# Eight places for gathered rows, gathers released five ahead of their transposing events, in a pairwise-interaction tower

### What is the reference?

```python
e = jnp.stack([tbl_0[ids[:, 0]], ..., tbl_31[ids[:, 31]]], axis=1)   # 1024 x 32 x 64
p = e[:, ROW]                                # the 496 pairs of fields
q = e[:, COL]
kp = jnp.einsum('bpj,ipj->bpi', p, kernel)
z = jnp.sum(kp * q, axis=-1)                 # 1024 x 496
h = jnp.concatenate([z, dense_ctx], axis=1)  # 1024 x 512
h = jnp.maximum(h @ W_top1 + b_top1, 0.0)    # 512
h = jnp.maximum(h @ W_top2 + b_top2, 0.0)    # 256
y = h @ W_top3
```

### Which lines change?

`raw` gets 8 places instead of 4, and as many semaphores `raw_in`. The list of releases is built with a lead of its own, `RAW_LEAD = 5`, where it was the number of places, 4. The order and number of all gathers, transposes, products and sums stay.

```diff
-RAW_RING = 4
+RAW_RING = 8
+
+RAW_LEAD = 5
...
-    out = [0, 0] + [len(LOOKUP) - 1] * (RAW_RING - 2)
-    for r in range(RAW_RING, len(GATHER)):
-        e = EVENT_OF[r - RAW_RING]
+    out = [0, 0] + [len(LOOKUP) - 1] * (RAW_LEAD - 2)
+    for r in range(RAW_LEAD, len(GATHER)):
+        e = EVENT_OF[r - RAW_LEAD]
         if TRANSPOSE_AT[e] >= EVEN_FROM:
             e = max(e, out[-1] + 1)
             if TRANSPOSE_AT[e] - TRANSPOSE_AT[e - 1] < EVEN:
                 e += 1
         out.append(e)
+    assert all(e >= EVENT_OF[r - RAW_RING] for r, e in enumerate(out) if r >= RAW_RING)
     return out
```

### What did one profiled run look like?

The page is one execution under the profiler, slowest core; times in us unless marked ns, Lnnn a source line. Parts: engine busy times, 40 slices in busy tenths (PEclk is TensorE's granted clock), DMA queues, the critical chain, the costliest instruction groups (busy, mean ns, idle before and its releaser), DMA issues.

```text
span 449.6 us, 10124 instructions
## 1 busy us (share of the span) xinstructions
PE 431.2 (96%) x4308; PEld 287.6 (64%) x4308; DVE 300.7 (67%) x300; ACT 70.9 (16%) x154; POOL 232.1 (52%) x249
## 2 busy tenths in 40 slices
PE   9979999999999999999999999999688889999997
PEld 6646677666666666676667777766465657764442
DVE  4757777777877778877888777777557668870000
ACT  1212011011211111112111011112011010101122
POOL 4677777777666666664666666645445540000000
PEclk9989999999999999999999999999989999999999
DMA  8544354441111111111111111111501100000000
GB/s 244 156 132 130 91 168 123 120 109 28 33 38 25 34 25 25 36 22 28 36 25 34 25 24 35 25 31 25 167 16 34 19 19 7 8 1 1 0 1 0
DMA packets 16513, 23.62 MB, mean 53 GB/s; under 512 B 5778, under 2 KB 9618, under 8 KB 16340
## 3 DMA queue, kind: packets, MB, share of 16 engines
q1 hardware_dynamic: 8080, 14.72, 10.9%
q0 software_dynamic: 7808, 8.01, 9.2%
q10 hardware_dynamic: 580, 0.23, 0.2%
HBM read 20.85 MB, written 0.00 MB: 46 GB/s over the span
## 4 chain that ended last, share of the span: by engine, by line
PE 85%; POOL 6%; DMA 5%; issue 3%; POOLq 0%; ACT 0%
PE kp L591 44%; PE z_ps L608 22%; PE kp L629 6%; POOL raw L418 6%; DMA raw<-in_tbl,ids_sb 5%; PE tr_ps L575 5%; PE kp L635 3%; PE tr_ps L565 2%; PE kp L550 1%; PE z_ps L565 1%; PE kp L642 0%; POOLq L260 0%; ACT prod L480 0%; POOL z_sb L408 0%; POOLq L721 0%
## 5 line engine op out<-in xcount | busy, mean ns | idle before, releaser
L528 DVE TENSOR_TENSOR prod<-kp,pair 128x1024 f32<-128x1024 f32 x224 | 260.2, 1218 | 95.9 <-PE kp L591 95.9
L418 POOL DMA_INDIRECT raw<-in_tbl,ids_sb x244 | 231.6, 949 | 135.5 <-PE tr_ps L575 67.6
L591 PE MATMUL kp<-pair,k_sb 64*128 64x256 f32 x1984 | 236.7, 387 | 0.0
L591 PEld LDWEIGHTS kp<-pair,k_sb 64*128 64x128 f32 x1984 | 186.9, 189 | 35.8 <-issue 7.8
L608 PE MATMUL z_ps<-prod,ones_sel 128*32 128x256 f32 x1984 | 120.3, 382 | 0.0
L608 PEld LDWEIGHTS z_ps<-prod,ones_sel 128*32 128x32 f32 x1984 | 58.0, 109 | 53.2 <-DVE prod L528 13.9
L436 ACT ACTIVATE pair<-tr_ps 128x256 f32<-128x256 f32 x63 | 24.1, 383 | 246.3 <-PE tr_ps L575 235.7
L575 PE MATMUL tr_ps<-ident,raw 128*128 128x128 f32 x122 | 26.6, 300 | 14.4 <-DMA raw<-in_tbl,ids_sb 14.4
L575 PEld LDWEIGHTS tr_ps<-ident,raw 128*128 128x128 f32 x122 | 12.3, 141 | 39.2 <-issue 39.2
L538 DVE TENSOR_TENSOR prod<-kp,pair 128x512 f32<-128x512 f32 x48 | 30.0, 681 | 0.0
L629 PE MATMUL kp<-z_sb,k_sb 128*128 128x512 f32 x64 | 28.0, 595 | 0.0
(11 more groups left out here) (15 smaller groups left out, 20.2 us busy)
## 6 DMA issues: line engine op xcount, KB each, us to landing
k_sb<-in_kd SPq DMA_DIRECT2D x14, 512.0 KB, 3.9
raw<-in_tbl,ids_sb POOLq DMA_INDIRECT x244
pair<-pair SPq DMA_DIRECT2D x32, 64.0 KB, 2.3
k_sb<-in_small SPq DMA_DIRECT2D x6, 256.0 KB, 6.1
k_sb<-in_w SPq DMA_DIRECT2D x1, 1024.0 KB, 5.1
hot_ids_sb<-in_hot_ids SPq DMA_DIRECT2D x3, 256.0 KB, 5.9
k_sb<-in_kd SPq DMA_DIRECT2D x3, 256.0 KB, 4.9
z_sb<-in_dense SPq DMA_DIRECT2D x1, 512.0 KB, 3.9
```

The source lines that it names most:

```text
L418: nc.gpsimd.indirect_dma_start(raw[:, r % RAW_RING, i, n, :], None, tables[f], bass.IndirectOffsetOnAxis(ap=ids_sb[:, 2 * b + i, f:f + 1], ...
L528: nc.vector.tensor_tensor(prod[:, u % PROD_RING, :, :].rearrange("p q (i n) -> p (q i) n", i=UNIT_SLOTS), kp[u % KP_RING][:, :, :].rearran ...
L591: last = nc.tensor.matmul(kp[u % KP_RING][:, q, i * WIDTH:(i + 1) * WIDTH], k_sb[rows, x, :], pair[rows, group_place(st, owner // 2), :], ...
```

### How long did it take before?

| | |
|---|---|
| time, median of 3 runs | 452.27 us (451.02 to 452.44) |
| profiled execution, its own time | 451.39 us |
| its span in the profile | 449.6 us |
| TensorE matmul (PE) busy | 431.2 us, 96% |
| TensorE weight load (PEld) busy | 287.6 us, 64% |
| VectorE (DVE) busy | 300.7 us, 67% |
| GpSimd (POOL) busy | 232.1 us, 52% |
| ScalarE (ACT) busy | 70.9 us, 16% |

### What was predicted before the run?

TensorE was taken to set the pace, without gaps except waits for rows in the last stage. 11.2 us of waits and 1.4 of slow matmuls sum to 12.6; 452.3 - 12.6 = 439.7, stated as 440.0 us, range 437.5 to 443.5.

### Did it help?

The edit saved 3.0% of the run time.

The changed kernel takes 438.37 us, median of 8 runs (437.45 to 438.87), beside 451.63 us for the kernel before in 8 runs of the same comparison (451.02 to 453.1). The ratio is 0.9701, with a 95% interval of 0.9687 to 0.9715: 13.3 us faster.

What follows compares the result with a forecast made beforehand.

Steps and rivals of the forecast that it cites:

- the wait of 3.75 us: At 327 us, behind the load of the dense layers' weights: TensorE's longest wait, to be covered by one period more, 5.9 us.
- nine steps of the last stage: Last stage: TensorE waited for gathered rows before the transposes of eight of nine events, 11.2 us in all.
- The wait for rows near the start: From 40 to 60 us: waits of about 3 us were to stay, since more places don't make the gathers faster.
- the 17 gathers: From 40 to 60 us: GpSimd issues them one each 1.18 us, without waiting for a release; no gain there.
- three short steps: At events 21, 37 and 53 of TRANSPOSE_AT: each pushes every later release back by one event for good.
- 11.2 of waits: Last stage: TensorE's waits for gathered rows before transposes, all covered by one period more; 11.2 us taken out.
- 1.4 of slow matmuls: Behind the longest wait, at 327 us: 32 records took 5.15 us instead of 3.73; 1.4 us taken out.
- The way to slower: First 100 us: earlier gathers collide with weight loads, TensorE waits four times for 3.75 us, 454.7 us; slower had chance 0.02.

### Why one event ahead is too little: the loop in the trace of before

The timeline of POOL in the kernel before, from 310 to 322 us, shows the gather that the transposes at 310.53 us release, and the first DMA of the next one, behind the transposes at 317.44 us:

```profile
311.21 0.94 POOL L418 DMA_INDIRECT raw<-in_tbl,ids_sb  x1 [2.27 <-PE tr_ps L575]
312.46 0.94 POOL L418 DMA_INDIRECT raw<-in_tbl,ids_sb  x1 [0.30 <-issue]
313.71 0.94 POOL L418 DMA_INDIRECT raw<-in_tbl,ids_sb  x1 [0.30 <-issue]
314.95 0.95 POOL L418 DMA_INDIRECT raw<-in_tbl,ids_sb  x1 [0.30 <-issue]
318.12 0.94 POOL L418 DMA_INDIRECT raw<-in_tbl,ids_sb  x1 [2.22 <-PE tr_ps L575]
```

The first DMA begins 0.68 us after the start of the transposes that release it (311.21 - 310.53), the fourth 3.74 us later (314.95 - 311.21), and the next transposes 2.49 us after that (317.44 - 314.95). Together that is 6.91 us, while TensorE has 5.89 us of work in a step. Where a gather is released by the event just before its own, this loop sets the pace, and each step loses 1.02 us.

### The experiments

All are the kernel before with one edit. Two theories stood against each other. By the late-release theory the last nine gathers (52 to 60) were asked for one event before use, and the gain is the event more that they got. By the other, the eight places bring it, by more gathers in flight or by the layout. Side rivals were the load of the dense weights and the earlier gathers.

### The places alone

```diff
-RAW_RING = 4
+RAW_RING = 8
+RAW_LEAD = 4
...
-    out = [0, 0] + [len(LOOKUP) - 1] * (RAW_RING - 2)
-    for r in range(RAW_RING, len(GATHER)):
-        e = EVENT_OF[r - RAW_RING]
+    out = [0, 0] + [len(LOOKUP) - 1] * (RAW_LEAD - 2)
+    for r in range(RAW_LEAD, len(GATHER)):
+        e = EVENT_OF[r - RAW_LEAD]
```

> The kernel before with eight places in raw, but every release as before (lead 4). If the late releases cost the time (late-release theory): no change, 451.6 us, within 0.3%, and TensorE still waits about 11.2 us for rows in the last stage. If the places themselves bring the gain (rival: more gathers may be in flight, or another layout of the buffer and more semaphores): 438 to 440 us.

Measured: 450.76 us beside 450.84, ratio 0.9996 (0.9984 to 1.0009). The groups on PE from 300 to 375 us still show the waits of the transposes:

```profile
L576 PE MATMUL tr_ps<-ident,raw 128*128 128x128 f32 x20 | 4.1, 289 | 10.2 <-DMA raw<-in_tbl,ids_sb 10.2
```

Places without earlier releases are worth nothing. The rival falls.

### The last nine releases alone, with four places

```diff
         out.append(e)
+    out = [e - (r >= 52) for r, e in enumerate(out)]
     return out
```

> The kernel before, still with four places; only gathers 52 to 60, those of the last nine events, are released one event earlier (by event r+1 in place of r+2). Late-release theory: the whole gain, 438.4 us (451.6 - 13.2), no wait of TensorE for rows after 300 us. Rival, the places: 451.6 us. Rival, that the earlier gathers of the first three stages share in the gain: something between, above 440 us.

Measured: 437.81 us beside 450.84, ratio 0.9713 (0.9695 to 0.9732): 13.0 us, the same as the whole change within the intervals. The same group on PE, 300 to 375 us:

```profile
L576 PE MATMUL tr_ps<-ident,raw 128*128 128x128 f32 x20 | 4.4, 300 | 0.0
```

Nine numbers in the list hold all of the gain. Neither the four more places nor the earlier release of the first 52 gathers has a share that can be seen.

### The dense weights loaded behind the gathers

```diff
-                if st == LAST and s == W_SLOTS:
+                if st == LAST and s == 80:
```

> The kernel before with one thing moved: the load of the dense layers' weights is issued before unit 226 in place of unit 198, behind the last transposes; nothing is left out. If each of the last nine events waits about 1.0 us by the late release alone and the weights add only to one (late-release theory): the wait of 3.75 us falls to about 1.0 and the slow matmuls behind it go, 2.75 + 1.6 = 4.4 us, so 447.3 us; eight waits of 0.9 to 1.1 us stay and perhaps a ninth. If the load of the weights is what puts the last stage behind (rival: memory traffic): about 438 to 440 us.

Measured: 448.36 us beside 450.84, ratio 0.9949 (0.9932 to 0.9966): 2.5 us less, where 4.4 were expected. The timeline of PE, at the transposes and the products that were slow before:

```profile
310.99 0.41 PE L575 MATMUL tr_ps<-ident,raw 128*128 128x128 f32 x2 [0.99 <-DMA raw<-in_tbl,ids_sb]
...
317.85 0.41 PE L575 MATMUL tr_ps<-ident,raw 128*128 128x128 f32 x2 [0.93 <-DMA raw<-in_tbl,ids_sb]
...
325.01 0.41 PE L575 MATMUL tr_ps<-ident,raw 128*128 128x128 f32 x2 [1.24 <-DMA raw<-in_tbl,ids_sb]
325.35 3.72 PE L591 MATMUL kp<-pair,k_sb 64*128 64x256 f32 x32
...
331.96 0.41 PE L575 MATMUL tr_ps<-ident,raw 128*128 128x128 f32 x2 [1.02 <-DMA raw<-in_tbl,ids_sb]
```

The long wait of 3.75 us is 1.24 here and the products behind it are back at 3.72 us, so both were the doing of the weights' load on top of a late release. But now all nine events wait, 9.1 us in all: the event behind the long wait had found its rows ready before, since the slow matmuls gave them the time, and now waits 1.02. From event 54 to event 63 this execution took 62.48 us (366.52 - 304.04), 3.66 less than before and 0.7 less than expected: the ninth wait and the 0.24 us more of the third event took back 1.3, and the other waits were 0.6 shorter. The rest, to the 2.5 us of the timed runs, has two candidates, and which of them it is stays open. The nine steps don't always take 66.14 us under the old releases: with the eight places and these same releases they took 65.25 us (368.86 - 303.61), and beside that the moved load saves 2.8 us. And in the profiled execution 1.33 us was lost near the start, where the step behind the first wait for rows (3.19 us) took 8.01 us (25.55 to 33.56) against 6.68 in the kernel before (26.39 to 33.07), with a granted clock of 0.62 over the 9 us from 25 us, against 0.81 over the 9 us from 26 us there. That slow start was hardly in all of the timed runs: three of the five had a mean clock of 0.996 in place of this one's 0.992. The weights' load explains a fifth of the loss by the timed runs (2.5 of 13.0 us) and 28% by the traces (3.66 of 13.16); nine waits of about one microsecond stand without it.

### Fifteen more gathers released one event before use

```diff
         out.append(e)
+    out = [e + (37 <= r < 52) for r, e in enumerate(out)]
     return out
```

> The kernel before with gathers 37 to 51 released one event later, so that the last 24 events have one period each between release and use in place of the last nine. Late-release theory: thirteen more events of a full step wait 1.03 us each (13.4 us), the event 53, whose step is 2.3 us in place of 5.9, waits about 4.6 us, and about 1.5 us of slow matmuls follow that: 451.6 + 19.5 = 471 us. If a release one event ahead isn't enough only in the last stage (rival: something else of that stage, such as the weights), about 452 to 456 us.

Measured: 471.11 us in one run, beside 450.84: 20.3 us slower. The timeline of PE around the short step:

```profile
299.89 0.41 PE L576 MATMUL tr_ps<-ident,raw 128*128 128x128 f32 x2 [1.01 <-DMA raw<-in_tbl,ids_sb]
306.91 0.41 PE L576 MATMUL tr_ps<-ident,raw 128*128 128x128 f32 x2 [1.09 <-DMA raw<-in_tbl,ids_sb]
...
313.80 0.66 PE L576 MATMUL tr_ps<-ident,raw 128*128 128x128 f32 x2 [4.55 <-DMA raw<-in_tbl,ids_sb]
314.38 2.08 PE L592 MATMUL kp<-pair,k_sb 64*128 64x256 f32 x8
...
323.43 0.44 PE L576 MATMUL tr_ps<-ident,raw 128*128 128x128 f32 x2
```

Thirteen events from 223.78 to 306.91 us wait 0.94 to 1.09 us each, 12.9 in all. The transposes at 313.80 come 6.89 us after the last, though TensorE had only 2.3 us of work between them: the loop sets the pace whatever the work is. The next step took 9.63 us (323.43 - 313.80) against 7.09 in the kernel before (303.55 - 296.46), 2.5 us for matmuls at a granted clock of 0.63 (window 314 to 321 us). 12.9 + 4.55 + 2.5 = 20.0 us, and 0.04 for each restart makes 20.5. It is one run, but the difference is far beyond the spread of 1.4 us that 14 runs of the kernel before show. A late release costs the same in the third stage as in the last.

### No pushes in the list

```diff
         e = EVENT_OF[r - RAW_RING]
-        if TRANSPOSE_AT[e] >= EVEN_FROM:
-            e = max(e, out[-1] + 1)
-            if TRANSPOSE_AT[e] - TRANSPOSE_AT[e - 1] < EVEN:
-                e += 1
         out.append(e)
```

> The kernel before, four places, with the branch that spaces out the releases taken out of the list: gather r is always released by event r-1, so that four events lie between release and use to the end, in place of four, three, two and one. If the pushes at events 21, 37 and 53 are what brings the late releases (late-release theory): the same gain as with the last nine released earlier, 437.8 us beside 450.8, and none more. Rival, that the spacing protects something (two gathers back to back at the short steps slow TensorE or VectorE, or rows come late there): above 439.5 us, with waits near 113, 205 or 296 us. Rival, that more lead than one event more gives a further gain: under 436.5 us.

Measured: 438.25 us beside 451.07, ratio 0.9703 (0.9682 to 0.9725). The timeline of PE at the third short step:

```profile
294.62 0.44 PE L571 MATMUL tr_ps<-ident,raw 128*128 128x128 f32 x2
296.92 0.44 PE L571 MATMUL tr_ps<-ident,raw 128*128 128x128 f32 x2
304.01 0.44 PE L571 MATMUL tr_ps<-ident,raw 128*128 128x128 f32 x2
309.90 0.44 PE L571 MATMUL tr_ps<-ident,raw 128*128 128x128 f32 x2
```

There is no wait at the short steps, and the step of 5.89 us holds to the end. The pushes are the source of the late releases, and without them four places are enough. Four events between release and use give no more than two.

### Why was the prediction right?

**The main cause.** The gain is the release of the last nine gathers sooner: each was asked for one event before its use, and now is two before it (the first of the nine three). With the nine releases moved by one event and nothing else, on four places, the kernel took 437.81 us beside 450.84; the whole change took 438.37 beside 451.63. With the eight places and the old releases it took 450.76.

**The place.** The prediction put the loss in nine steps of the last stage and said that the stages before it gain nothing. Between the transposes of event 54 and those of event 63 the trace has 13.16 us less, and from there to the end 79.91 us in both kernels. The wait for rows near the start stayed as forecast, 3.21 us after 3.27. It is a single one, at 26 us and not after 40, where the prediction spoke of several; and the 17 gathers that it counted from 40 to 60 us are single DMAs, four to a gather, that start 1.25 us apart. Neither slip touches the sum, since in both readings GpSimd issues there without waiting for a release.

**The mechanism.** It said that three short steps push the releases back until a gather is asked for only by the event before its own. With the pushes taken out of the list, on four places, the kernel took 438.25 us beside 451.07. With fifteen more gathers released that late it took 471.11 us: thirteen more waits of 0.94 to 1.09 us, and one of 4.55 where TensorE's step is short. The trace has the loop behind it: 0.68 us from the transposes to the first DMA, 3.74 to the fourth, 2.49 until the rows can be used, 6.91 us in all against 5.89 us of work.

**The size.** 12.6 us were forecast, 11.2 of waits and 1.4 of slow matmuls; the timed runs gave 13.3, the nine steps 13.16. What was left out is small: the transposes behind the long wait were slow as well (0.62 us in place of 0.44), and each wait costs 0.03 to 0.07 us beside the time that is put down to it, since the step without a wait is 5.89 us and not 5.92. The median of before was also 0.6 us higher in the first three runs (452.27) than in the comparison. The forecast of 440.0 us was 1.6 us too high: 0.7 by the gain, 0.6 by the median of before, 0.3 by rounding 439.7 up. The waits were read from one execution, and with the eight places and the old releases the same nine steps took 0.9 us less: that the size came within 0.7 us is in part luck.

**The weights' load.** The prediction put the one long wait of 3.75 us behind the load of the dense layers' weights. With that load moved behind the last gather the wait was 1.24 us and the products after it took 3.72 us in place of 5.15. The windows of the kernel before show the load and its end (length; PE, PEld, DVE, ACT, POOL busy; clock, DMA share, GB/s):

```profile
321.00:324.00 3.00, 2.37 (x38) 1.04 (x34) 2.65 (x3) 0.00 (x0) 1.75 (x2) 1.00 0.98 392
324.00:327.00 3.00, 0.00 (x0) 0.00 (x0) 0.00 (x0) 0.00 (x0) 0.00 (x0) 1.00 0.49 156
327.00:334.00 7.00, 6.88 (x58) 5.08 (x62) 3.99 (x4) 1.43 (x3) 3.77 (x4) 0.76 0.11 21
```

From 321 to 324 us, when the last DMA of the gather is issued, the DMA engines are 98% busy; the transposes start 5.01 us after it was issued (322.11 to 327.12) in place of 2.49. The Trainium skill, "DMA: Bandwidth & Descriptors", "Queues, rings and completion order", says that a DMA engine takes turns between the queues that have work, a packet each. By that rule a small gather would get through beside a large load, only later. The trace doesn't bear that out: from 321.5 to 324 us one of the gather's 96 remaining packets moved, beside 163 of the queue that the load is on, and the last of them came by 325.8 us, when the load's last had passed by 325.6. Why is not shown. In the changed kernel the load holds up a gather as well: no packet of its queue moved from 317.5 to 320.5 us, though its DMAs were issued from 314.99 to 318.73 us. But that gather had moved its 128 packets by 322.6 us and was needed at 326.05, so with a step more in hand nothing waited.

The moved load saved 2.5 us of time and not the 4.4 that were expected of that run. The slow matmuls had hidden the wait of the event behind them, which came back as 1.02 us; a wait that is taken out can uncover the next one as long as the loop itself is too slow.

**The way to slower.** It was feared that gathers started earlier would meet the loads of the products' weights in the first 100 us. No wait of the transposes but the one at 25.56 us is in the trace after.

### What carries over to other kernels?

Where a producer is released by its consumer's progress, add up the loop (release to issue, issue, landing) and compare it with the work in one step: the loop has to fit into the work between release and use. Here 6.91 us didn't fit into one step of 5.89, so the loop set the pace; it fits into two, and four brought nothing more. Look at a computed release list as a list: here a rule that should only even out three steps shifted everything behind them for good, and the loss came where the lead had run out, 200 us after the first push. And before buying more buffers, ask whether the ones at hand are released in time; four were enough here.

### What did the runs show of the hardware that was not expected?

A wait of TensorE costs more than itself once it is long. After waits of 0.88 to 1.47 us the next 32 records took 3.72 or 3.73 us where their rows were read. After 3.75 us the granted clock was 0.76 over the next 7 us, a mix of the two levels of 2.4 and 1.2 GHz, and after 4.55 us it was 0.63. That added 1.6 and 2.5 us. It doesn't grow evenly with the wait: after 3.47 us, with eight places and the old releases, it was 1.65, and after 3.74 us, with fifteen more late releases, 1.42 (7.54 and 7.31 us for a step of 5.89). The Trainium skill, "TensorE: Matmul & The Clock Gate", "HAM oscillation — how this bites in real kernels", says that waits for a DMA between bursts of matmuls can put the engine back to half clock; the trace agrees for the long waits and shows none of it for the short ones.

The same wait near the start cost different amounts in different executions: behind 3.27 us of it the step took 6.68 us (clock 0.81 over 9 us), behind 3.19 us, in the kernel with the moved load, 8.01 us (0.62). Up to there the two kernels do the same. A difference of 1.3 us between two profiles can come from this alone.
